# Three products on head and remainder in place of one plain f32 product, and a new order in front of the attention

**Trace summary.** How to read it: one execution, slowest core, us unless ns; L and a number is a source line. 1 busy time by engine, 2 the same in 40 slices (tenths; PEclk the granted TensorE clock), 3 DMA queues, 4 the chain that set the end, 5 groups by cost and what they waited for, 6 DMA issues and landing times.

```text
span 338.6 us, 6129 instructions
## 1 busy us (share of the span) xinstructions
PE 325.0 (96%) x2016; PEld 178.8 (53%) x2017; DVE 251.5 (74%) x311; ACT 219.0 (65%) x385; POOL 148.0 (44%) x144
## 2 busy tenths in 40 slices
PE   6899999979999999999999999999989999999994
PEld 2464465533333333333333333335878888888883
DVE  5446489988999999899999996375785765756123
ACT  1384213266888888888888899995756576675200
POOL 6207974516874040240704013142988753534062
PEclk9999999999999999999999999999999999999998
DMA  6833907349290494300041000924011111111045
GB/s 212 280 118 135 178 9 246 85 154 187 59 240 18 181 425 178 155 3 3 0 130 60 4 3 2 372 110 155 16 62 33 62 46 46 46 46 47 15 113 152
DMA packets 19590, 37.14 MB, mean 110 GB/s; under 512 B 4420, under 2 KB 11972, under 8 KB 18404
## 3 DMA queue, kind: packets, MB, share of 16 engines
q1 hardware_dynamic: 15312, 30.03, 28.1%
q0 software_dynamic: 1264, 4.06, 4.1%
q10 hardware_dynamic: 2992, 2.75, 2.5%
HBM read 26.39 MB, written 10.22 MB: 108 GB/s over the span
## 4 chain that ended last, share of the span: by engine, by line
PE 77%; DVE 9%; issue 6%; POOL 3%; DMA 2%; ACT 1%; POOLq 0%; ACTq 0%; DVEq 0%
PE ps L1216 21%; PE ps L1224 20%; PE ps L1060 7%; PE ps L1326 5%; PE ps L1123 5%; DVE negmax L646 4%; PE ps L1311 3%; PE ps L1308 3%; PE ps L1313 3%; POOL work L1022 2%; PE ps L1320 2%; PE ps L1102 1%; DMA work<-sorted_y,dest_i 1%; DMA resid<-x 1%; PE ps L1278 1%
## 5 line engine op out<-in xcount | busy, mean ns | idle before, releaser
L646 DVE TENSOR_REDUCE negmax<-ps 128x1 f32<-128x1024 f32 x128 | 152.9, 1220 | 20.0 <-PE ps L1123 19.6
L522 ACT ACTIVATE probs<-ps 128x512 f32<-128x512 f32 x172 | 92.0, 601 | 13.6 <-PE ps L1216 10.1
L1216 PE MATMUL ps<-stacks 50*128 50x512 f32 x256 | 88.7, 449 | 0.1
L1123 PE MATMUL ps<-stacks 48*128 48x512 f32 x256 | 85.5, 445 | 2.2 <-DVE negmax L646 2.2
L1216 PEld LDWEIGHTS ps<-stacks 50*128 50x128 f32 x256 | 38.1, 184 | 58.7 <-ACT probs L522 35.1
L1224 PE MATMUL ps<-probs,v_ones 128*32 128x256 f32 (+1 forms) x568 | 51.8, 436 | 0.0
L522 ACT ACTIVATE resid<-ps 128x512 f32<-128x512 f32 x84 | 45.6, 602 | 7.7 <-PE ps L1216 6.6
L997 POOL TENSOR_TENSOR staged<-arena,staged 128x1024 fp32r<-128x1024 f32 x15 | 35.6, 2377 | 31.1 <-ACT staged L550 31.1
L1123 PEld LDWEIGHTS ps<-stacks 48*128 48x128 f32 x256 | 35.3, 185 | 14.2 <-DVE negmax L646 9.6
L550 ACT CAST staged<-arena 128x1024 fp32r x30 | 31.2, 1044 | 12.5 <-PE ps L1313 12.4
L1060 PE MATMUL ps<-work 128*128 128x512 f32 x64 | 33.4, 640 | 1.0 <-ACT probs L511 0.9
(11 more groups left out here) (146 smaller groups left out, 389.2 us busy)
## 6 DMA issues: line engine op xcount, KB each, us to landing
arena<-gate_up SPq DMA_DIRECT2D x8, 1024.0 KB, 6.6
arena<-down SPq DMA_DIRECT2D x8, 512.0 KB, 7.7
parts_k<-parts SPq DMA_DIRECT2D x8, 256.0 KB
parts_q<-parts SPq DMA_DIRECT2D x8, 256.0 KB
sorted_x<-den POOLq DMA_DIRECT2D x1, 1920.0 KB, 8.4
tile_x<-sorted_x SPq DMA_DIRECT2D x15, 128.0 KB, 2.0
sorted_y<-probs ACTq DMA_DIRECT2D x15, 128.0 KB, 1.7
stacks<-parts_k SPq DMA_DIRECT2D x6, 256.0 KB, 4.4
```

The lines of the kernel that those rows point to most:

```text
L522: nc.scalar.activation(probs_of[step % 3][:, j, :], ps[:, ring_bank(e), :], ACT.Exp, scale=HD ** -0.5).then_inc(ring_read, 1)
L646: nc.vector.tensor_reduce(negmax[:, c, side, 4 * jj + qt:4 * jj + qt + 1], ps[:, 2 + 2 * (i % 2):4 + 2 * (i % 2), :], AX.XY, ALU.max, nega ...
L1123: last = pe.matmul(ps[:, 2 + 2 * (n % 2) + kh, :], q_stack[rows, g, c, jj, qt * P:(qt + 1) * P], k_stack[rows, g, jj, kh * HALF:(kh + 1) * ...
L1216: pe.matmul(ps[:, ring_bank(e), :], k_stack[rows, g, j % SLOTS, kt * P:(kt + 1) * P], q_stack[rows, g, c, j % SLOTS, :], start=True, stop= ...
```

**Starting point.**

| | before |
|---|---|
| three runs, median (lowest to highest) | 342.86 us (339.87 to 342.94) |
| the profiled execution, its own time / its span | 340.39 us / 338.6 us |
| busy: TensorE matmul (PE) / weight load (PEld) | 325.0 us (96%) / 178.8 us (53%) |
| busy: VectorE (DVE) / ScalarE (ACT) / GpSimd (POOL) | 251.5 us (74%) / 219.0 us (65%) / 148.0 us (44%) |
| granted TensorE clock, mean | 0.997 |
| VectorE's 128 row maxima | 152.9 us, 1220 ns each, idle before them 20.0 us |
| the plain f32 products of the shared expert, 64 records | 33.4 us |

**Task.**

```python
xn = layernorm(x)                                     # 1024 x 256
q_lat = xn @ Wq_down.T + bq_down                      # 64 columns each: the latents
kv_lat = xn @ Wkv_down.T + bkv_down
q_half = q_lat @ Wq_up.T + bq_up                      # 128 columns
k_half = kv_lat @ Wk_up.T + bk_up
q = concat([q_half, rotary(q_half)]); k = concat([k_half, rotary(k_half)])
v = kv_lat @ Wv_up.T + bv_up
attn = softmax(q @ k.T / 4) @ v                       # 16 heads of 16
logits = xn @ router_w.T                              # 8 experts, the top one is taken
expert = (up * silu(gate)) @ down                     # gate, up = (xn * sigmoid(top logit)) @ gate_up
shared = (silu(xn @ shared_gate_w) * (xn @ shared_up_w)) @ shared_down_w   # 512 inner columns
return x + attn @ Wo.T + bo + shared + expert
```

**Change tried.** The operands of the latents, the shared products and the router become a head and a remainder. `x_head` is written by ScalarE straight from PSUM, `x_low` by VectorE as PSUM minus `x_head`; the shared weights are split by VectorE into contiguous tiles of 128 columns (column block c of the inner 512 in place of every fourth column, and the down weights' rows are loaded to match); the latent weights are split by ScalarE and GpSimd. Each product of the latents and the shared expert is the sum of head by head, head by remainder and remainder by head. The router keeps its f32 operands, but runs on heads and remainders of the tokens in turn, with its weights padded to 32 columns, into four strips of one PSUM bank; the matmuls that turn the logits add the two feature halves. The fixed order of the front is changed, with the last two calls of the shared products in step 0 of the attention, and some loads are issued in another order.

```diff
...
-        x_t = work[:, 4 * T:6 * T].rearrange("p (k t) -> p k t", k=KH)
         sgu = work[:, 2 * T:4 * T].rearrange("p (k n) -> p k n", k=KH)
+        x_head = [nc.alloc_sbuf_tensor_at(f"x_head{c}", [P, KH, HALF], F32R, offset=(resid_at, den_at + 4 * T)[c]) for c in range(2)]
+        x_low = nc.alloc_sbuf_tensor_at("x_low", [P, KH, T], F32R, offset=work_at + 4 * 4 * T)
+        gate_head = nc.alloc_sbuf_tensor_at("gate_head", [P, KF, KH, P], F32R, offset=resid_at + 4 * T)
+        up_head = nc.alloc_sbuf_tensor_at("up_head", [P, KF, KH, P], F32R, offset=den_at)
+        sgu_head = (gate_head, up_head)
+        sgu_low = nc.alloc_sbuf_tensor_at("sgu_low", [P, KH, GU], F32R, offset=work_at + 4 * 2 * T)
...
+        def sgu_rows(of, w, a):
+
+            return of[:, :, w * F:(w + 1) * F].rearrange("p k (c n) -> p c k n", c=KF)[:, a:a + 2]
...
+            sp.dma_start(lat_wt, lat_w.rearrange("(p k) n -> p k n", k=KH)).then_inc(latw_in, 16)
             sp.dma_start(cst[:, :], consts).then_inc(consts_in, 16)
-            sp.dma_start(lat_wt, lat_w.rearrange("(p k) n -> p k n", k=KH)).then_inc(latw_in, 16)
-            sp.dma_start(lat_bias[:, :], lat_b).then_inc(latw_in, 16)
+            sp.dma_start(lat_bias[:, :], lat_b).then_inc(latb_in, 16)
...
+            sp.dma_start(v_wt, v_w).then_inc(vw_in, 16)
+            sp.dma_start(v_bias, v_b.partition_broadcast(P)).then_inc(vw_in, 16)
...
-            store_parts(4, 1)
             negmax_load(0, 0, 0)
-            for n in range(5, 8):
+            for n in range(4, 8):
                 store_parts(n, 1)
+            negmax_load(1, 0, 1)
             for n in range(4, 8):
                 sp.wait_ge(parts_stored[n], 32)
...
-            negmax_load(1, 0, 1)
...
-            sp.dma_start(sdn, sdn_w.rearrange("(p k) n -> p k n", k=KF)).then_inc(tail_in, 16)
+            sp.dma_start(sdn, sdn_w.rearrange("(k p) n -> p k n", k=KF)).then_inc(tail_in, 16)
...
-            act.dma_start(v_wt, v_w).then_inc(vw_in, 16)
-            act.dma_start(v_bias, v_b.partition_broadcast(P)).then_inc(vw_in, 16)
...
-            for hf in range(2):
-                act.wait_ge(xt_psum, 2 * hf + 1)
-                nc.scalar.copy(x_t[:, 0, hf * HALF:(hf + 1) * HALF], ps[:, 2 * hf, :]).then_inc(xt_ready_a, 1)
-            act.wait_ge(latw_in, 32)
+            act.wait_ge(latw_in, 16)
+            nc.scalar.copy(lat_parts[:, 0, :, :], lat_wt).then_inc(lat_head_ready, 1)
             for c in range(2):
+                for k in range(KH):
+                    act.wait_ge(xt_psum, 2 * c + k + 1)
+                    nc.scalar.copy(x_head[c][:, k, :], ps[:, 2 * c + k, :]).then_inc(x_head_ready, 1)
+
+            def latents(c):
                 act.wait_ge(lat_psum, c + 1)
                 nc.scalar.activation(lat[:, c * HALF:(c + 1) * HALF], ps[:, 4 + c, :], ACT.Identity,
                                      bias=lat_bias[:, 0:1]).then_inc(lat_ready, 1)
+
+            act.wait_ge(latb_in, 16)
+            latents(0)
+            latents(1)
...
+            nc.scalar.copy(logit_t, ps[:, 6, :]).then_inc(lgt_ready, 1)
...
-            for hf in range(2):
-                dve.wait_ge(xt_psum, 2 * hf + 2)
-                nc.vector.tensor_copy(x_t[:, 1, hf * HALF:(hf + 1) * HALF], ps[:, 2 * hf + 1, :]).then_inc(xt_ready_v, 1)
+            for c in range(2):
+                for k in range(KH):
+                    dve.wait_ge(x_head_ready, 2 * c + k + 1)
+                    nc.vector.tensor_tensor(x_low[:, k, c * HALF:(c + 1) * HALF], ps[:, 2 * c + k, :], x_head[c][:, k, :].bitcast(F32),
+                                            ALU.subtract).then_inc(x_low_ready, 1)
             nc.vector.tensor_copy(before_bf[:, :], before).then_inc(casts_ready, 1)
             nc.vector.tensor_reduce(ones_col[:, :], ident.rearrange("p (s r) -> p s r", s=SIDES)[:, :, KROWS:ROWS], AX.XY,
                                     ALU.add).then_inc(ones_col_set, 1)
+
+            nc.vector.tensor_tensor(both_k, ident.rearrange("p (c k d) -> p c k d", c=2, k=KH)[:, :, 0, 0:E],
+                                    ident.rearrange("p (c k d) -> p c k d", c=2, k=KH)[:, :, 1, 0:E], ALU.add).then_inc(both_k_ready, 1)
+
+            def split_shared(a):
+                for w in range(2):
+                    head = sgu_head[w][:, a:a + 2, :, :]
+                    nc.vector.tensor_copy(head, sgu_rows(sgu, w, a)).then_inc(sgu_heads, 1)
+                    dve.wait_ge(sgu_heads, a + w + 1)
+                    nc.vector.tensor_tensor(sgu_rows(sgu_low, w, a), sgu_rows(sgu, w, a), head.bitcast(F32), ALU.subtract).then_inc(sgu_lows, 1)
+
+            dve.wait_ge(sgu_in, 16)
+            split_shared(0)
...
+            split_shared(2)
...
-                                            ps[:, 7 - t // 2 % 2, (t % 2) * H:(t % 2) * H + H].rearrange(groups, r=2, j=GH, d=HD)[:, :, r],
+                                            ps[:, 7, (t % 2) * H:(t % 2) * H + H].rearrange(groups, r=2, j=GH, d=HD)[:, :, r],
...
             v_out(0)
             v_out(1)
+            front_pair(4)
+            front_pair(6)
+            front_pair(8)
+            v_out(2)
+            v_out(3)
+            front_pair(10)
+            dve.wait_ge(lg_psum, NT)
+            nc.vector.tensor_copy(lg, ps[:, 6, 0:NT * E].rearrange("p (t e) -> p t e", t=NT)).then_inc(lg_ready, 1)
+            front_pair(12)
+            v_out(4)
+            v_out(5)
+            front_pair(14)
+            negmax_cut(0, 0)
+            negmax_turn(0)
             dve.wait_ge(lg_ready, 1)
             nc.vector.tensor_reduce(top, lg, AX.X, ALU.max).then_inc(top_ready, 1)
+            front_pair(16)
             dve.wait_ge(top_ready, 1)
             route(nc.vector.tensor_tensor(pick, lg, top.unsqueeze(2).to_broadcast([P, NT, E]), ALU.is_equal))
-            for n in range(12, 14):
-                row_max(n, 0, n)
-            v_out(2)
-            v_out(3)
             route(nc.vector.tensor_tensor(pick2, pick, weight_of, ALU.mult))
-            route(nc.vector.tensor_reduce(pickmax, pick2, AX.X, ALU.max))
-            for n in range(14, 16):
-                row_max(n, 0, n)
-            v_out(4)
-            v_out(5)
-            negmax_cut(0, 0)
-            negmax_turn(0)
-            for n in range(16, 18):
-                row_max(n, 1, n % 16)
             v_out(6)
             v_out(7)
-            for n in range(18, 20):
-                row_max(n, 1, n % 16)
+            front_pair(18)
+            route(nc.vector.tensor_reduce(pickmax, pick2, AX.X, ALU.max))
             route(nc.vector.tensor_tensor(onehot, pick2, pickmax.unsqueeze(2).to_broadcast([P, NT, E]), ALU.is_equal))
             nc.vector.tensor_copy(onehot_bf, onehot.rearrange("p t e -> p (t e)")).then_inc(onehot_ready, 1)
-            for n in range(20, 22):
-                row_max(n, 1, n % 16)
+            front_pair(20)
             dve.wait_ge(rank_psum, 1)
             nc.vector.tensor_copy(ranks.rearrange("p a t e -> p (a t e)"), ps[:, 7, 0:2 * NT * E]).then_inc(ranks_ready, 1)
-            for n in range(22, AHEAD):
-                row_max(n, 1, n % 16)
+            front_pair(22)
+            front_pair(24)
...
+            pool.wait_ge(lat_head_ready, 1)
+            nc.gpsimd.tensor_tensor(lat_parts[:, 1, :, :], lat_wt, lat_parts[:, 0, :, :].bitcast(F32), ALU.subtract).then_inc(lat_low_ready, 1)
...
+            nc.gpsimd.memset(router_strips, 0.0).then_inc(router_set, 1)
+            pool.wait_ge(router_in, 16)
+            pool.wait_ge(router_set, 1)
+            nc.gpsimd.tensor_copy(router_strips[:, :, 0:E], router_t).then_inc(router_ready, 1)
...
-            pe.wait_ge(latw_in, 32)
+            pe.wait_ge(lat_low_ready, 1)
             for c in range(2):
-                pe.wait_ge(xt_ready_a, c + 1)
-                pe.wait_ge(xt_ready_v, c + 1)
                 for k in range(KH):
-                    last = pe.matmul(ps[:, 4 + c, :], lat_wt[:, k, :], x_t[:, k, c * HALF:(c + 1) * HALF],
-                                     start=(k == 0), stop=(k == KH - 1))
+                    pe.wait_ge(x_head_ready, 2 * c + k + 1)
+                    for part in range(2):
+                        pe.matmul(ps[:, 4 + c, :], lat_parts[:, part, k, :], x_head[c][:, k, :], start=(k == 0 and part == 0), stop=False)
+                for k in range(KH):
+                    pe.wait_ge(x_low_ready, 2 * c + k + 1)
+                    last = pe.matmul(ps[:, 4 + c, :], lat_parts[:, 0, k, :], x_low[:, k, c * HALF:(c + 1) * HALF], start=False, stop=(k == KH - 1))
                 last.then_inc(lat_psum, 1)
...
-                if i == 0:
-                    pe.wait_ge(sgu_in, 16)
+                if k == 0 and u in (0, 2):
+                    pe.wait_ge(sgu_lows, u + w + 1)
                 if k == 0 and n >= 2:
                     pe.wait_ge(gu_read, n if n == 2 * NT - 1 else n - 1)
```

(170 more changed lines are left out.)

5 lines of the change are left out of this document (1 added, 4 removed).

**Outcome.** The edit cost 1.8% of the run time.

The changed kernel takes 347.37 us (median of four runs, 345.11 to 350.17); the kernel before took 341.38 us beside it. The ratio is 1.0181, with a 95% interval of 1.0123 to 1.0238: slower by 1.2 to 2.4%, where 335 us had been forecast.

What follows compares the result with a forecast made beforehand. TensorE was taken to set the pace from 25.1 to 69.0 us. That stretch was to shrink by 6.4 us and start 1.5 to 2 us earlier, moving the end by about 8 us: 335 us, range 331 to 339.5.

Steps and rivals of the forecast that it cites:

- front stretch: 25.1 to 69.0 us, where TensorE was busy 43.2 of 43.9 us; expected in about 37.5 us.
- later steps keep their pace: Steps behind the stretch were to take as long as before, so the end moves by about 8 us.
- The gain of 6.4 us in the stretch: Between 25.1 and 69.0 us: expected in about 37.5 us, 6.4 less, with TensorE and VectorE waiting for each other.
- VectorE's 34.2 us stay: Between 25.1 and 69.0 us VectorE's busy time was to remain 34.2 us, binding almost as much as TensorE.
- TensorE's work: Between 25.1 and 69.0 us TensorE's busy time was to fall from 43.2 to about 35 us.
- A call: Shared product as three rounded matmuls, 0.70 us instead of 1.02; twenty-four in the stretch were to save 7.7 us.
- the 0.23 us between rounded matmuls: Start-to-start spacing of TensorE's matmuls on the rounded type, used to price each call of three at 0.70 us.
- 1.9 us for the router: Router's two calls become eight matmuls in four column strips: some 1.9 us instead of 3.8 if the strips overlap.
- VectorE's new work: Eight casts and subtractions of shared weights, two more remainders, at most 0.69 us each, mostly in waits before the first maximum.
- The sum: Whole kernel: stretch 6.4 us shorter and starting 1.5 to 2 us earlier, so the end moves by about 8 us.
- The way to the other side: Shared weights land late, VectorE's split delays query and key parts, first maximum 3 us later, interlock eats the rest: about 346 us.
- the load of the rounded products: Rival in the follow-up forecasts: rounded matmuls load TensorE so much that its clock is cut whatever it idles; no chance given.

**Why the prediction was wrong.**

The forecast was 335 us, from a front stretch (25.1 to 69.0 us) that shrinks by 6.4 us, starts 1.5 to 2 us earlier, and is followed by steps that keep their pace. It came out at 347.37 us against 341.38.

**Main cause.** The changed kernel lets TensorE run out of work, and the chip then grants it 1.2 GHz in place of 2.4 for a long while. In the profiled execution it stood still for 2.23 us up to 77.91 us and then ran at half rate until about 104 us. In 78 to 104 us VectorE did 15.26 us of work. The changed kernel with this gap and one near 58 us filled by matmuls that nobody reads, and with one line of the load order put back, had come just as far at 78 us and kept its clock: there VectorE did 24.11 us in the same stretch, 8.9 us more, of the 10.9 us between the two spans (347.4 and 336.5 us). Two parts of the change bring this about. The arithmetic on heads and remainders is not one of them, since that kernel has it too:

- **The load order, the larger part by the ratios.** The second set of negated row maxima is loaded ahead of the query and key stacks of group 2, and that load waits for VectorE. So group 2's stacks are issued at 89 us and not at 75, back to back with group 3's and with the scatter of the sorted tokens. In four kernels with this order the scatter landed 7 to 8 us after its last issue, against 2.5 us in the kernel before, and GpSimd, VectorE and TensorE waited in turn near 110 us. This one line, put into the kernel before, cost 4.0% (353.16 us, ratio 1.0366 to 1.0432): TensorE stood still for 2.96 us and ran at half rate for some 24 us behind it. Undone alone in the changed kernel, it brought 342.97 us, ratio 1.0016 (0.9973 to 1.0059) in place of 1.0181. In the profiled execution of the changed kernel this gap does not show, since TensorE reached the place late; it comes out once the early fall is removed, and with the early gaps filled alone the kernel still took 344.59 us (one gap) and 348.14 us (both). That executions of the changed kernel with a shorter early fall run into it as well is inferred from the times; no trace of one was taken.
- **The products taken out of the attention's first steps.** VectorE's routing chain (74.4 to 76.8 us) then finds TensorE with nothing to do: it stood still for 2.23 us there, against 0.93 us at most in the kernel before. Filling this gap and the one near 58 us, with the load order undone, brought 338.39 us and the only ratio below 1: 0.9921 (0.9876 to 0.9965), about 1% less than with the order undone alone. What each of the two gaps has of this was not tested. Putting the products back closed the gap but brought 355.45 us, so this part is shown by the fillers alone.

**The step that failed** is "later steps keep their pace". It priced the steps behind the stretch at the granted clock of 1.00 that every row before showed. In the profiled execution the maximum of tile 24 still started 1.5 us earlier than before, but the last maximum 8.2 us later (211.8 against 203.6 us): the later steps lost some 9.6 us where the forecast had them lose nothing. The Trainium skill ("TensorE: Matmul & The Clock Gate", section "HAM oscillation — how this bites in real kernels") describes a fall of this kind: a wait that makes the gate throttle, so that the next work starts slow. The traces agree in part: falls stood behind standstills of 1.88, 2.23 and 2.96 us, but others came without one or stayed out behind one (see what is left open), and TensorE could be 100% busy at half rate for 26 us before it was granted full rate again.

**The gain of 6.4 us in the stretch** failed as well: from the first maximum to that of tile 24 it took 42.9 us in place of 43.2. Until its middle a gain was there: the maximum of tile 16 started 5.7 us earlier than before (51.39 against 57.13 us), that of tile 24 only 1.5 us (67.58 against 69.03). Of the 4.3 us lost between them, 2.0 are the two routing operations held up behind GpSimd (2.41 us in place of 0.42), and 1.6 a group of nine rounded matmuls from 60.0 us on, which at half rate started 0.43 us apart and not 0.23 (3.83 us, where such a group took 2.27 at full rate). The statement that VectorE's 34.2 us stay failed by 3 us: it was busy 37.15 us, of which these held-up operations are 2.0 and maxima that now start earlier, and so fall into the stretch, 1.0.

TensorE's work was the term that was mis-sized: forecast at about 35 us in the stretch, it was busy 41.0. A call (one feature half of a product) was put at 0.70 us in place of 1.02; with the ends of its groups it came to 0.80 us in place of 0.98, so that 24 calls saved some 4.4 us and not 7.7. The matmuls that turn the logits, 1.95 us for 0.67, had been left out, and the slow clock at 60 us cost 1.6. These three make up about the 6 us.

**What was right:** the 0.23 us between rounded matmuls inside a group, 1.9 us for the router, and VectorE's new work fitting into its waits ahead of the first maximum, which came 1.2 us earlier. The sum was too large all the same: with the gaps near 58, 76 and 108 us removed, the profiled span is 336.5 us against 338.6, some 2 us in place of 8 (that kernel has nineteen matmuls of filler in it, and a fall of some 3 us near 43 us).

**The way to the other side that the forecast named,** shared weights landing late and the first maximum 3 us later, did not happen; the time on the other side came by another road.

**Rival: the load of the rounded products pulls the clock down.** Ten more matmuls at the gap removed the fall at 78 us. The kernel before, with plain products only, lost its clock in two ways: with four product calls moved (at 77 us) and with the one load moved (behind the standstill at 112 us). As the cause of these falls the rival is out. It is not tested for a shorter fall near 43 us, of some 3 us, which came in four of the six traces that have the changed front and in none of the three with the old one.

**Left open:** what exactly makes the clock fall and return. With the four product calls moved in the kernel before, it fell at 77 us though no pause above 0.7 us lay in the nine us ahead; a pause of 2 us at 62 us in another run cost nothing; and falls lasted from 3 to 26 us. With the products back in steps 0 and 1 of the changed kernel the time was worse still (355.45 us), with a fall at 70 us and a second behind a standstill of 2.9 us near 113 us; why the first one came there was not settled. Nor is the load order undone a full repair: the ten executions of that kernel ran from 340.49 us (granted clock 0.984) to 355.64 us (0.935). Of the loads whose order the change altered, only this one line was tested.

**What to carry to other kernels.**

Before moving filler work off an engine, ask which wait it hid: TensorE's shared products covered VectorE's routing chain, and without them 2.23 us of standing still lay open. Read the granted clock as a result, stretch by stretch, and price a standstill of TensorE as a risk: here some cost no more than their own 2 us, others up to 26 us at half rate on top. And treat the order in a DMA queue as part of the schedule: a load that waits for a late result holds back everything issued behind it, and pushes it onto transfers that others wait for.

**What the runs showed of the hardware that was not expected.**

- At half rate TensorE was 100% busy on scores, maxima and weighings from 78 to 104 us and stayed there, while the dense products on 128 rows from 60.0 to 63.6 us were followed by full rate after 3.6 us. The kind of work does not settle it: with the load order undone alone, the clock came back after 10 us (77 to 87 us) on the same kind of steps.
- A fall can come without a pause: in the changed kernel with both gaps filled and the load order undone one ran from about 42.6 to 46 us, behind the sixteen small matmuls of the logits (128 x 8), with TensorE busy throughout.
- A scatter of eight parts, 1.05 MB, landed 2.5 us (in another kernel 4.5 us) after its last issue where one group's stacks were loaded beside it, and 7 to 8 us after with two groups'.
